# Fetching the expert results by per-column tile counts, with most additions on GpSimd

### What does this kernel compute?

```python
topk_idx, topk_weight = _gate(hs, gate_weight, bias)      # 6 of 16 experts per row
comb = zeros((T, E)).at[arange(T)[:, None], topk_idx].add(topk_weight)
for e in range(E):
    inter = silu(hs @ gate_proj[e].T) * (hs @ up_proj[e].T)
    out = out + comb[:, e:e + 1] * (inter @ down_proj[e].T)
...
return x + attention(xn) + (out + shared_out)
```

### What was edited?

The tile ordering gets one more part, so that columns 0 to 4 are complete earlier. The kernel works out, per column, the last tile that it uses, and GpSimd waits for that tile (plus the ring of four result buffers) instead of for a bound. Results go into `xs_dram`, over the rows that a tile has already read. GpSimd adds columns 0 to 11 itself; VectorE adds columns 12 and 13 behind the tile loop and columns 14 and 15 after the normalising. Before some of the later fetches GpSimd waits for the fetch before to land. The extra steps on TensorE and VectorE that turn the slots into tile counts are left out below.

```diff
-PARTS = 7
+FLOORS = 2
+PARTS = FLOORS + len(MARKS)
...
-GROUPS = ((0, 3), (3, 6), (6, 9), (9, 12), (12, 14), (14, 15), (15, 16))
+GROUPS = ((0, 3), (3, 5), (5, 7), (7, 9), (9, 12), (12, 14), (14, 15), (15, 16))
 WIDE = 3
 FETCHES = tuple((first, last, k) for first, last in GROUPS for k in range(TOP))
+OWN = 5 * TOP
 FEW, PLACES = 4, 7
-ADD_AT = {}
-for _n in range(24):
-    ADD_AT.setdefault(76 + 14 * _n // 9, []).append(_n)
+NEEDS_AT = 34
...
 def place_of(n):
-    return n % FEW if n < 2 * FEW else n % PLACES
+    return n % FEW if n < OWN + FEW else (FEW + n - OWN - FEW) % PLACES
...
-                sp.dma_start(y_dram[t * P:(t + 1) * P, :], y_s[:, t % YRING, :]).then_inc(put[t % YRING], 16)
+                sp.dma_start(xs_dram[t * P:(t + 1) * P, 0:H], y_s[:, t % YRING, :]).then_inc(put[t % YRING], 16)
...
-            def stored(c):
-
-                for i in range(YRING):
-                    pool.wait_ge(put[i], 16 * len(range(i, DONE[c], YRING)))
-
+            def stored(first, last):
+
+                for c in range(first, last):
+                    need = pool.value_load(needs[0:1, c:c + 1], min_val=YRING + 1, max_val=NT + YRING)
+                    pool.wait_ge(needs_ok, 1)
+
+                    pool.wait_ge(y_sb, need)
+
+            def add_own(n):
+
+                first, last, _ = FETCHES[n]
+                acc = yacc[:, first * H:last * H]
+                pool.wait_ge(got[place_of(n)], 16 * fetched(n))
+                if n:
+                    pool.wait_ge(own_added, n)
+                nc.gpsimd.tensor_tensor(acc, acc, places[place_of(n)][:, 0:(last - first) * H], ALU.add).then_inc(own_added, 1)
+
+            pool.wait_ge(y_ok, NBLK)
+            pool.wait_ge(needs_ok, 1)
             for n, (first, last, k) in enumerate(FETCHES):
-                if k == 0 and first in DONE:
-                    stored(first)
-                if before_at(n) is not None:
-
-                    pool.wait_ge(added, before_at(n) + 1)
-                elif n >= FEW:
-                    pool.wait_ge(att_ok, 2 * B)
+                if k == 0:
+                    stored(first, last)
+                before = before_at(n)
+                if before is None:
+                    if n >= FEW:
+                        pool.wait_ge(att_ok, 2 * B)
+                elif before < OWN:
+                    pool.wait_ge(own_added, before + 1)
+                else:
+                    pool.wait_ge(added, before - OWN + 1)
+                if n > OWN and n % 2 == 0 and last - first > 1:
+
+                    pool.wait_ge(got[place_of(n - 1)], 16 * fetched(n - 1))
                 for c in range(first, last):
                     o, there = c * KEEP + k, (c - first) * H
-                    nc.gpsimd.indirect_dma_start(places[place_of(n)][:, there:there + H], None,
-                                                 y_dram[0:DONE[max(d for d in DONE if d <= first)] * P, :],
+                    nc.gpsimd.indirect_dma_start(places[place_of(n)][:, there:there + H], None, xs_dram,
                                                  bass.IndirectOffsetOnAxis(slot_i[:, o:o + 1], 0)).then_inc(got[place_of(n)], 16)
+                if 2 <= n < OWN + 2:
+                    add_own(n - 2)
...
+            for t in range(NT - YRING, NT):
+                act.wait_ge(put[t % YRING], 16 * (t // YRING + 1))
+                act.wait_ge(y_sb, t + YRING)
+                nc.scalar.activation(idle[:, :], lane_f[:, :], ACT.Copy).then_inc(y_sb, 1)
...
                     settle()
+                    dve.wait_ge(own_added, TOP * sum(first < TILES * (b + 1) for first, _ in GROUPS[:OWN // TOP]))
                     dve.wait_ge(added, sums.value())
                     nc.vector.tensor_tensor(acc, acc, part.rearrange("p t c -> p c t"), ALU.add).then_inc(norm_ok, 1)
...
-                for n in ADD_AT.get(t, ()):
-                    add_results(n)
                 if t >= NORM_AT:
                     next(late)
             assert next(heads, None) is None
-            for i, _ in enumerate(late):
-                if i % 2:
-                    add_results(sums.value())
-            for n in range(sums.value(), len(FETCHES)):
+            for n in range(OWN + sums.value(), len(FETCHES)):
+                if FETCHES[n][0] < GROUPS[-2][0]:
+                    add_results(n)
+            for _ in late:
+                pass
+            for n in range(OWN + sums.value(), len(FETCHES)):
                 add_results(n)
```

More of the change, by code:

```diff
@@ L93 @@
 LO_POOL = 2
-ROUTE_PLAN = {-1: 22, 0: 1, 1: 17, 2: 14, 3: 12, 4: 12}
+ROUTE_PLAN = {-1: 22, 0: 1, 1: 17, 2: 15, 3: 13, 4: 13}
 HEADS_FIRST = {7: 1, 8: 1, 9: 1, 10: 1}
@@ L227, in build @@
         xs_dram = nc.dram_tensor("xs_dram", [NT * P, XW], F32).ap()
-        y_dram = nc.dram_tensor("y_dram", [NT * P, H], F32).ap()
         yacc = at("yacc", [P, TOK * H])
@@ L244, in build @@
         slot_i = at("slot_i", [P, KEEP * TOK], I32)
+        until_i = at("until_i", [TOK, 1], I32)
+        needs = at("needs", [1, TOK], I32)
         w_row = at("w_row", [1, RT], I32)
@@ L304, in build @@
         ediag = at("ediag", [P, P], F32R)
-        whole = at("whole", [P, (len(MARKS) + 1) * NE], I32)
+        whole = at("whole", [P, PARTS * NE], I32)
         assert cursor[0] <= after_w, cursor[0] - after_w
@@ L323, in build @@
         got = [sem(f"got{i}") for i in range(PLACES)]
-        added = sem("added")
+        added, own_added = sem("added"), sem("own_added")
+        latest_ok, latest_ps, until_ok, until_ps, needs_ok = (
+            sem("latest_ok"), sem("latest_ps"), sem("until_ok"), sem("until_ps"), sem("needs_ok"))
         masks, zeros, gen, stat = sem("masks"), sem("zeros"), sem("gen"), sem("stat")
@@ L348, in build @@
         row = cst[:, C_ROW:CONSTS]
+        latest, until = rstd, mv[0:TOK, 0, 0:1]
         begins = sc[:, 0:5 * (PARTS + 1) * NE].rearrange("p (n e) -> p n e", n=5)
@@ L431, in store_out @@
             engine.wait_ge(norm_ok, (c1 - 1) // TILES + 1)
-            engine.wait_ge(added, TOP * sum(first < c1 for first, _ in GROUPS))
+            if GROUPS[OWN // TOP][0] < c1:
+                engine.wait_ge(added, TOP * sum(first < c1 for first, _ in GROUPS[OWN // TOP:]))
             for run, b_of, r in lane_runs():
@@ L980, in down_tile, with latest_slots, columns_needed @@
                 last.then_inc(yt_ps, 1)
+            def latest_slots():
+                pe.wait_ge(latest_ok, 1)
+                nc.tensor.transpose(misc[0][0:TOK, 0:P], latest[:, :], ident[:, :]).then_inc(latest_ps, 1)
+            def columns_needed():
+                pe.wait_ge(until_ok, 1)
+                nc.tensor.transpose(misc[0][0:1, P:P + TOK], until, ident[0:TOK, 0:TOK]).then_inc(until_ps, 1)
             def transpose_attention(j):
@@ L1035, in _ @@
                     columns(t + 2)
+                if t == NEEDS_AT - 2:
+                    latest_slots()
+                if t == NEEDS_AT + 6:
+                    columns_needed()
                 for j in TRANSPOSES_AT.get(t, ()):
+                    if j == 0:
+                        pe.wait_ge(needs_ok, 1)
                     transpose_attention(j)
@@ L1244, in routing @@
                 dve.wait_ge(prefix_ps, 1)
-                do(nc.vector.tensor_copy(whole[:, 0:2 * NE], counts[:, 0:2 * NE]))
-                do(nc.vector.tensor_scalar(whole[:, 2 * NE:], counts[:, NE:], P - 1.0, None, ALU.add))
+                do(nc.vector.tensor_copy(whole[:, 0:FLOORS * NE], counts[:, 0:FLOORS * NE]))
+                do(nc.vector.tensor_scalar(whole[:, FLOORS * NE:], counts, P - 1.0, None, ALU.add))
                 settle()
@@ L1251, in routing @@
                 yield
+                started = upto[:, (FLOORS + 1) * NE:(FLOORS + 2) * NE]
+                tt(started, started, upto[:, FLOORS * NE:(FLOORS + 1) * NE], ALU.max)
                 tt(tiles[:, every_part], upto[:, every_part], upto[:, 0:PARTS * NE], ALU.subtract)
@@ L1273, in routing @@
                 pos = misc[0][:, 0:TOK * NE].rearrange("p (c e) -> p c e", e=NE)
-                beyond = (VAL, MORE, SAME, COUNT, ONE, SC)
+                beyond = (VAL, MORE, SAME, COUNT, ONE, SC, EIGHT)
                 for n, to in enumerate(beyond):
@@ L1283, in routing @@
                     yield
-                settle(3)
+                settle(4)
                 do(nc.vector.tensor_tensor(ce(TWO), ce(TWO), ce(beyond[0]), ALU.add))
@@ L1293, in routing @@
                 settle(1)
-                do(nc.vector.tensor_tensor(ce(TWO), ce(TWO), ce(beyond[3]), ALU.add))
+                do(nc.vector.tensor_tensor(ce(beyond[3]), ce(beyond[3]), ce(beyond[6]), ALU.add))
+                yield
+                tt(ce(TWO), ce(TWO), ce(beyond[3]), ALU.add)
                 yield
@@ L1322, in routing @@
                 nc.vector.tensor_scalar(ediag[:, :], ident[:, :], one, None, ALU.mult).then_inc(ediag_ok, 1)
```

(23 more changed lines are left out.)

### Where does the old version spend its time?

One profiled execution on the slowest core, in us unless ns is written; L12 is line 12 of the kernel. 1 busy time (PEld: TensorE's weight loads), 2 busy tenths in 40 slices (PEclk: granted clock), 3 DMA queues, 4 the chain that ended last, 5 costly groups with the idle time before them and its releaser, 6 DMA issues.

```text
span 511.2 us, 7330 instructions
## 1 busy us (share of the span) xinstructions
PE 419.4 (82%) x1981; PEld 320.3 (63%) x1981; DVE 360.7 (71%) x587; ACT 228.6 (45%) x609; POOL 228.8 (45%) x221
## 2 busy tenths in 40 slices
PE   5699987999988798899998999897994199999600
PEld 5698876798655566677776767565772077766400
DVE  2548941588897686999999999967950035568971
ACT  3543433235464443654767646623461154474300
POOL 2701174654677756640000000074877544457672
PEclk9559988999999999999999999987996589999955
DMA  8999924597455555477432333253666367445553
GB/s 197 347 350 392 408 107 165 176 326 228 142 166 183 178 178 194 154 222 214 134 106 83 98 95 110 77 156 107 187 189 165 103 171 204 137 144 160 154 167 90
DMA packets 65957, 91.55 MB, mean 179 GB/s; under 512 B 8448, under 2 KB 57344, under 8 KB 65664
## 3 DMA queue, kind: packets, MB, share of 16 engines
q1 hardware_dynamic: 54144, 63.02, 39.7%
q0 software_dynamic: 9216, 25.96, 16.3%
q10 hardware_dynamic: 2560, 2.10, 1.6%
HBM read 43.48 MB, written 47.57 MB: 178 GB/s over the span
## 4 chain that ended last, share of the span: by engine, by line
PE 60%; DVE 15%; issue 10%; another core or an unknown queue 5%; ACT 4%; SPq 2%; DMA 1%; POOL 1%; DVEq 1%; POOLq 0%; ACTq 0%
PE gate L955 19%; PE ps_y L978 14%; PE ps_y L971 4%; PE ps_y L910 4%; PE up L945 3%; PE misc L850 3%; PE up L888 3%; PE gate L888 3%; PE misc L816 3%; DVE qkv L1056 2%; DVE prod L1056 2%; DVE inter_s L1475 2%; DVE yacc L1557 2%; PE misc L1005 1%
## 5 line engine op out<-in xcount | busy, mean ns | idle before, releaser
L955 PE MATMUL gate<-wrec,xgT 128*128 x444 | 154.9, 472 | 2.8 <-DVE inter_s L1475 1.5
L585 POOL DMA_INDIRECT xs_dram<-xrow,slot_i x96 | 104.7, 1091 | 64.1 <-DMA xs_dram<-xrow,slot_i 25.9
L605 POOL DMA_INDIRECT gat<-y_dram,slot_i x50 | 56.6, 1133 | 142.6 <-DMA y_dram<-y_s 109.3
L978 PE MATMUL ps_y<-wrec,interT 88*128 x444 | 118.1, 390 | 0.1
L1475 DVE SCALAR_TENSOR_TENSOR inter_s<-gate,xg,gate_s 128x176 f32<-128x176 f32 x111 | 43.8, 394 | 82.3 <-ACT gate_s L710 50.3
L955 PEld LDWEIGHTS gate<-wrec,xgT 128*128 128x128 f32 x444 | 77.2, 194 | 30.1 <-issue 6.9
L978 PEld LDWEIGHTS ps_y<-wrec,interT 88*128 88x128 f32 x444 | 78.2, 197 | 7.5 <-issue 0.6
L730 ACT ACTIVATE y_s<-ps_y 128x256 f32<-128x256 f32 x107 | 41.1, 384 | 60.9 <-PE ps_y L978 37.7
L971 PE MATMUL ps_y<-ident,inter_s 128*88 128x128 f32 x222 | 44.0, 281 | 29.4 <-issue 13.0
L971 PEld LDWEIGHTS ps_y<-ident,inter_s 128*88 128x88 f32 x222 | 26.0, 125 | 66.6 <-issue 43.8
L710 ACT ACTIVATE gate_s<-gate 128x176 f32<-128x176 f32 x111 | 35.4, 319 | 71.8 <-PE gate L955 50.4
(11 more groups left out here) (215 smaller groups left out, 654.8 us busy)
## 6 DMA issues: line engine op xcount, KB each, us to landing
xg<-xs_dram SPq DMA_DIRECT2D x111, 136.0 KB
y_dram<-y_s SPq DMA_DIRECT2D x111, 128.0 KB
xs_dram<-zrow SPq DMA_DIRECT2D x1, 9384.0 KB, 33.7
wrec<-wexp SPq DMA_DIRECT2D x14, 608.0 KB
xs_dram<-zrow SPq DMA_DIRECT2D x14, 408.0 KB
xn_dram<-xrow SPq DMA_DIRECT2D x8, 256.0 KB, 3.3
qkv<-xn_dram SPq DMA_DIRECT2D x8, 256.0 KB
xs_dram<-xrow,slot_i POOLq DMA_INDIRECT x96
```

Source lines behind the costliest of these rows:

```text
L585: nc.gpsimd.indirect_dma_start(xs_dram[0:DONE[max(d for d in DONE if d <= c)] * P, :], bass.IndirectOffsetOnAxis(slot_i[:, o:o + 1], 0), x ...
L605: nc.gpsimd.indirect_dma_start(places[place_of(n)][:, there:there + H], None, y_dram[0:DONE[max(d for d in DONE if d <= first)] * P, :], b ...
L955: last = nc.tensor.matmul(guA[t % 2][:, 0:2 * I], xgT[:, t % 2, k * P:(k + 1) * P], wrec[:, bass.ds(record + k * 2 * I, 2 * I)], start=(k ...
L978: last = nc.tensor.matmul(ps_y[:, t % 2 * 2 * H:t % 2 * 2 * H + H], interT[:, t % 2, k * P:(k + 1) * P], wrec[0:HALF, bass.ds(record + KT ...
```

### How fast was the old version?

| | before |
|---|---|
| time, median of 3 (lowest to highest) | 509.09 us (506.57 to 511.18) |
| profiled execution: its time / its span | 513.27 us / 511.2 us |
| PE busy | 419.4 us (82%) |
| DVE busy | 360.7 us (71%) |
| ACT busy | 228.6 us (45%) |
| POOL busy | 228.8 us (45%) |

### Did it help?

Faster: a run takes 2.5% less time than it did.

The changed kernel takes 496.18 us (median of 4, 495.13 to 496.70) where the kernel before took 509.88 us on the same chip: a ratio of 0.9751 (95% interval 0.9707 to 0.9795), 13.7 us less. The forecast was 487 us with a range of 471 to 505.

What follows compares the result with a forecast made beforehand. The prediction saw the reachable loss in a loop stretch held up by GpSimd's fetch burst and in the 35 us end. Terms of -9 and -13 us summed to -22 us, giving 487 us, range 471 to 505.

Steps and rivals of the forecast that it cites:

- -9 in the loop: Tile loop, 383 to 410 us: additions between fetches thin the burst, regaining half of TensorE's 19 us idle, -9 us.
- -13 in the end: From 476 us on: VectorE's remaining adds and normalising plus 6.4 us of storing take about 22 us instead of 35.
- instructions held up by a burst of fetches: Tile loop, 383 to 410 us: GpSimd's back-to-back fetches were read as the reason TensorE is busy only 8.20 of 27 us.
- just in time for the last tile: GpSimd's 96 fetches and 30 adds were to take 188 us, from 290 to 478 us, ending with the tile loop.
- The first fetch: Tile loop: GpSimd's first fetch was to move from 332.6 us, after 69 tiles, to near 290 us, about 54 tiles.
- 30 additions off VectorE: The change was to take 30 adds off VectorE; GpSimd would do them at no more than 1.8 us each.
- The way to a slower time that the prediction named: GpSimd becomes the last engine: fetches starting only at 332 us end at 520 us, kernel about 529 us; slower 0.10.

### Why was the prediction right in direction, and where its sum was off?

The main cause of the 13.7 us is that a standstill in the tile loop is gone. In the kernel before, GpSimd issued indirect fetches back to back, mostly 1.25 us apart for tens of microseconds, and in one stretch of 27 us TensorE was busy for 8.20 us and VectorE for 1.47. In the changed kernel the 30 additions stand between the fetches, and the loop has no such stretch: from tile 87 to the last tile it takes 71.9 us where it took 100.3 us in a second profile of the kernel before. With the additions left out, and fetches dense again, the loop stood still three times (21.1, 17.8 and 18.9 us) and the kernel took 539.01 us. With two memsets in place of each addition (37.3 us in all against 46.9) there was no standstill and it took 490.31 us. Thinning one run of fetches in the kernel before left no gap over 9.1 us there and let one of 15.8 + 11.1 us come up in the next dense run. No run took the standstill out of the kernel before without putting another in its place.

The whole difference by stretches, profile against second profile of before: start of the loop +4.6 us, tiles 0 to 63 -0.2, tiles 63 to 87 +9.8, tiles 87 to 110 -28.4, end +0.1; together -14.1, and the spans differ by 494.7 - 508.7 = -14.0 us. The forecast of -22 us was made of -9 in the loop and -13 in the end. That the measured time came to lie in the forecast range is in part luck: the loop gave much more than forecast, the end gave nothing, and two costs had no term.

- The prediction read the idle time of TensorE from 383 to 410 us as instructions held up by a burst of fetches. That was right. Its size was wrong: half of the 19 us idle there (-9) was put down, and -28.4 us came over tiles 87 to 110 (-24.7 against the first profile of before). Some 20 of the 28.4 us, an estimate, are one gap of 23.4 us, where a tile of this stretch takes 3.1 us in the changed kernel (71.9 us for 23 tiles). TensorE, whose clock fell after the idle time, was also busy for 78.0 us with the tiles that now take it 71.1: its mean granted clock there was 0.85, between its two levels of 1.2 and 2.4 GHz, and is now 1.00, the upper one. The additions did not thin the effect, they ended it.
- The prediction let the end, from the last tile on, fall from 35 to 22 us (-13). This is the step that failed: it stayed at 34.5 us. The 22 us were VectorE's remaining work and the storing, without the fetches of the last columns. These stand behind the loop in both kernels: 14 fetches came after the last tile's VectorE step before, 16 after. VectorE's part hardly changed either, as 18 of the 20 additions that stood behind the loop before are still there (VectorE busy for 17.99 us of the end, 19.89 in the second profile of before). GpSimd was also late by the prediction's own numbers: 96 fetches and 30 additions were to take 134 + 54 = 188 us, from 290 to 478 us, "just in time for the last tile", but with 9 us regained in the loop the last tile would come at about 468. Measured, the 188 us became 185.6, with the additions at 46.9 where 54 was put down, and the fetches with their gaps and waits at 138.7 where 134 was. The first fetch came at 300.6 us, at tile 58 and not 54, GpSimd's last fetch ended at 486.2 us, and the last tile's VectorE step came at 460.2 us. In the kernel with the additions left out GpSimd was ahead of the loop, and the end was still 29.0 us: so its lateness is worth about 5.5 of the 12.5 us that the end missed, as an estimate from that run.
- The prediction took 30 additions off VectorE. There they were 24, over three columns each (the changed kernel cuts the same work into 30), and 22 of these 24 stood inside the loop, so that taking them off did not shorten the end. The way to a slower time that the prediction named, GpSimd as the last engine, came true for the end, without making the kernel slower.
- A cost was missed altogether: an addition on GpSimd holds up a VectorE operation that runs beside it. Operations of 128x1024 that take 1.22 us took 2.0 to 3.5 us there, and tiles 63 to 87, which go at VectorE's pace, took 74.7 us against 64.9. With memsets in place of the additions they took 61.0 us, and VectorE was busy for 342.1 us in the whole kernel, against 361.0 with the additions. The Trainium skill, page "SBUF — State Buffer", section "Who interferes with whom", states this: a VectorE instruction with two SBUF inputs contends with a GpSimd instruction that reads SBUF, not with one that only writes it. The trace agrees on both sides, 1329 ns on average for one group with the additions, 1214 with memsets.
- The steps that turn slots into tile counts had no term. From tile 35 to 45, where they run, the three kernels that have them took 26.3 to 27.0 us, and the four profiles without them 24.8: 1.5 to 2.2 us.
- The 4.6 us by which the loop starts later are not shown to be the change's. Two kernels that are the same as before up to there (one run of fetches thinned, and eight loads moved) started at 135.6 and 136.2 us, two profiles of the kernel before at 131.1 and 131.2, and the changed kernel at 135.8. But those two had made up for it by tile 63 (308.1 and 309.1 us, before 307.8 and 309.1), where the changed kernel stood at 313.6 and its two variants at 312.9 and 310.3. What of this, beyond the tile counts, is the change's stays open.

### What carries over to other kernels?

Look at how densely GpSimd issues indirect transfers while other engines hand work to each other. Here a run of tens of them without a pause cost more than the work that spaced it (539.01 us without that work, 496.18 with it), and slowing one part of the run moved the trouble to the rest, which was then issued in one go (1% slower). Beside a VectorE that sets the pace, additions on GpSimd cost time (74.7 us for 24 tiles) that memsets did not (61.0 us); so put there work that does not read SBUF, or move the additions to where VectorE is idle, which was not tried here. Add up an engine's whole chain from its first possible start, and compare its end with the end of the loop as it will be after the gain, not as it was. For the end of a kernel, list what stands behind the last tile before and after: what stands there in both is no gain.

### What did the runs show of the hardware that was not expected?

In the standstill of the kernel before, the trace shows instructions that do not wait for work. Two pairs of copies on ScalarE needed transposes that TensorE had ended by 385.1 us:

```profile
383.81 0.38 PE L990 MATMUL misc<-ident,xrow 128*128 128x128 f32 x2
384.63 0.41 PE L990 MATMUL misc<-ident,xrow 128*128 128x128 f32 x2 [0.44 <-issue]
...
402.30 0.74 ACT L757 ACTIVATE qkv<-misc,cst 128x128 f32<-128x128 f32 x2 [3.82 <-remote]
...
407.19 0.74 ACT L757 ACTIVATE qkv<-misc,cst 128x128 f32<-128x128 f32 x2 [4.16 <-remote]
```

The copies began at 402.30 and 407.19 us, with 3.8 and 4.2 us of idle time between them and the instructions ahead that no known event ended. TensorE stood idle for up to 7.2 us at a time between one instruction and the next.

Every gap of 10 us or more from tile to tile lay in a run of 18 or more fetches mostly 1.25 us apart, and the last gap in a run ended 1.7 to 6.4 us after the run's last fetch began. Each of the five profiles with such a run beside the loop has one; runs of 9 and of 12 fetches beside the loop brought none. With two fetches in 3.7 us, as between the changed kernel's additions, it did not come. The Trainium skill, page "SBUF — State Buffer", section "Who interferes with whom", says that a DMA never contends with a compute engine, and that TensorE and ScalarE never wait on anyone; its subject there is SBUF's ports. Here both stood still through dense fetches (TensorE busy for 8.20 us of 27, ScalarE for 4.35), so where that sentence is read as more than a statement on ports, the measurement decides. What exactly carries the delay, the signals between engines or the issuing or loading of instructions, and at which spacing it starts, was not tried and stays open.
